# Rotary embedding from one projection with DMA-swapped rows, and block-diagonal keys in two GpSimd products per quarter

## The diff under test

In the first attention each group is projected once. ScalarE copies it from PSUM to `flat`, and issues two DMAs that write the even rows of `flat` to the odd rows of `swap` and the odd to the even. VectorE multiplies `flat` by cos, `swap` by a sine table whose sign alternates by row (made once at the start), and adds. TensorE projects a group one quarter sooner than before, and eight groups ahead of the loop where there were seven. In both attentions GpSimd makes `kbd` in two products per quarter, one for each half of the heads, with the four images as one more dimension. In the second attention the maximum and the subtraction read the scores from PSUM, the copy to `P` is gone, and TensorE waits for `s_shift` of four quarters before to write a score bank again.

```diff
@@ -194,7 +194,7 @@
         s3row = sb("s3row", [128, E], to=tok)
         b3row = sb("b3row", [128, E], to=tok)
         wa = [sb(f"wa{a}", [128, 2, 3 * E], to=tok) for a in range(2)]
-        wrot = sb("wrot", [128, 2, 2 * E], to=tok)
+        sign = sb("sign", [96, 1], to=tok)
         wp0 = [sb(f"wp0_{a}", [128, E], to=tok) for a in range(2)]
         wp1 = [sb(f"wp1_{a}", [65, E], to=tok) for a in range(2)]
 
@@ -226,6 +226,8 @@
         vrep = [sb(f"vrep{u}", [104, BI, E], to=att) for u in range(2)]
         qkT = [sb(f"qkT{u}", [96, 4, NTOK, BI], to=att) for u in range(2)]
         rope = [sb(f"rope{u}", [96, 2, NTOK, BI], to=att) for u in range(2)]
+        flat = [sb(f"flat{u}", [96, NTOK, BI], to=att) for u in range(2)]
+        swap = [sb(f"swap{u}", [96, NTOK, BI], to=att) for u in range(2)]
 
         NT = sb("NT", [128, 2, NTOK, NIMG], to=att)
         X = sb("X", [128, NTOK, E], to=att)
@@ -369,6 +371,8 @@
         qk_mm = sem("qk_mm")
         qk_out = sem("qk_out")
         qk_ready = sem("qk_ready")
+        swapped = [sem(f"swapped{u}") for u in range(2)]
+        rope_steps = sem("rope_steps")
         kbd_ready = sem("kbd_ready")
         s_mm = sem("s_mm")
         s_out = sem("s_out")
@@ -581,11 +585,10 @@
                         pool.wait_ge(qk_ready, 4 * (t + NITS * a + 1))
                     pool.wait_ge(s_mm, n + 1)
                     for h in range(2):
-                        for j in range(4):
-                            last = pool.tensor_tensor(
-                                kbd[sub % 2][:, h, j, :].rearrange("p (g k) -> p g k", g=6),
-                                bc(qkT[u][:, 2 + h, :, 4 * sub + j], 1, 6),
-                                bc(headmask[:], 2, NTOK), ALU.mult)
+                        keys4 = qkT[u][:, 2 + h, :, 4 * sub:4 * sub + 4].rearrange("p k j -> p j k")
+                        last = pool.tensor_tensor(
+                            kbd[sub % 2][:, h].rearrange("p j (g k) -> p j g k", g=6),
+                            bc(keys4, 2, 6), bc(bc(headmask[:], 1, 4), 3, NTOK), ALU.mult)
                     last.then_inc(kbd_ready, 1)
 
                 with pool.Fori(0, NITS // 2) as i:
@@ -721,7 +724,7 @@
 
             conv0(0, 0, 0)
             conv0(0, 1, 1)
-            pe.wait_ge(w_built, 2)
+            pe.wait_ge(w_built, 4)
             for k in range(2):
                 step(0, k)
             with pe.Fori(0, NSB - 1) as i:
@@ -787,21 +790,20 @@
 
                 def qk(t, m):
 
-                    for rot in range(2 if a == 0 else 1):
-                        q = 8 * t + 2 * m + rot if a == 0 else 8 * NITS + 4 * t + m
-                        w = wrot if rot else wa[a]
-                        pe.wait_ge(qk_out, q + 1)
-                        for h in range(2):
-                            last = pe.matmul(ps[0:96, (2 * m + rot if a == 0 else m) % 2, 0:NTOK * BI],
-                                             w[:, h, 96 * m:96 * m + 96],
-                                             NT[:, h, :, bass.ds(t * BI, BI)],
-                                             start=(h == 0), stop=(h == 1))
-                        last.then_inc(qk_mm, 1)
+                    q = 4 * (t + NITS * a) + m
+                    pe.wait_ge(qk_out, q + 1)
+                    for h in range(2):
+                        last = pe.matmul(ps[0:96, m % 2, 0:NTOK * BI], wa[a][:, h, 96 * m:96 * m + 96],
+                                         NT[:, h, :, bass.ds(t * BI, BI)], start=(h == 0), stop=(h == 1))
+                    last.then_inc(qk_mm, 1)
 
                 def scores(t, u, sub):
                     n = 4 * (t + NITS * a) + sub
                     pe.wait_ge(kbd_ready, n + 1)
-                    pe.wait_ge(s_out, n + 1)
+                    if a == 0:
+                        pe.wait_ge(s_out, n + 1)
+                    else:
+                        pe.wait_ge(s_shift, n - 3)
                     v = sub % 2
                     for j in range(4):
                         for h in range(2):
@@ -852,16 +854,18 @@
                             scores(t, u, sub + 2)
                         elif not final:
                             scores(t + 1, 1 - u, sub - 2)
-                        if sub == 0 and not final:
+                        if a == 0 and not (final or static_last(t)):
+                            qk(t + 2, sub)
+                        elif a == 1 and sub == 0 and not final:
                             qk(t + 1, 3)
-                        elif sub > 0 and not (final or static_last(t)):
+                        elif a == 1 and sub > 0 and not (final or static_last(t)):
                             qk(t + 2, sub - 1)
                         outputs(t, sub)
 
                 pe.wait_ge(tr_out, NQ * (a + 1))
                 pe.wait_ge(ones_set, 1)
                 values()
-                for m in range(7):
+                for m in range(7 if a else 8):
                     qk(m // 4, m % 4)
                 scores(0, 0, 0)
                 scores(0, 0, 1)
@@ -1075,11 +1079,21 @@
             def attention(a):
                 def qk_copy(t, u, m):
 
-                    act.wait_ge(qk_mm, 8 * NITS + 4 * t + m + 1)
-                    act.wait_ge(s_mm, 4 * (t + NITS * a) - 4 + 2)
-                    act.activation(qkT[u][:, m], ps[0:96, m % 2, 0:NTOK * BI], ACT.Identity).then_inc(qk_out, 1)
-                    act.wait_ge(qk_out, 8 * NITS + 4 * t + m + 1 + 2)
-                    act.sem_inc(qk_ready, 1)
+                    q = 4 * (t + NITS * a) + m
+                    act.wait_ge(qk_mm, q + 1)
+                    if a == 0:
+                        if not (isinstance(q, int) and q < 2):
+                            act.wait_ge(qk_ready, q - 1)
+                        act.activation(flat[m % 2][:], ps[0:96, m % 2, 0:NTOK * BI].rearrange("p (s i) -> p s i", i=BI),
+                                       ACT.Identity).then_inc(qk_out, 1)
+                        act.wait_ge(qk_out, q + 1 + 2)
+                        for side in range(2):
+                            act.dma_start(swap[m % 2][side:96:2], flat[m % 2][1 - side:96:2]).then_inc(swapped[m % 2], 16)
+                    else:
+                        act.wait_ge(s_mm, 4 * (t + NITS * a) - 4 + 2)
+                        act.activation(qkT[u][:, m], ps[0:96, m % 2, 0:NTOK * BI], ACT.Identity).then_inc(qk_out, 1)
+                        act.wait_ge(qk_out, q + 1 + 2)
+                        act.sem_inc(qk_ready, 1)
 
                 def exps(t, sub):
                     n = 4 * (t + NITS * a) + sub
@@ -1117,7 +1131,9 @@
                             values(i + u, 1 - u, 0)
                         if not (final and sub >= 2):
                             exps(t + (sub + 2) // 4, (sub + 2) % 4)
-                        if a == 1 and sub == 0 and not final:
+                        if a == 0 and not (final or static_last(t)):
+                            qk_copy(t + 2, u, sub)
+                        elif a == 1 and sub == 0 and not final:
                             qk_copy(t + 1, 1 - u, 3)
                         elif a == 1 and sub > 0 and not (final or static_last(t)):
                             qk_copy(t + 2, u, sub - 1)
@@ -1133,9 +1149,8 @@
                 act.wait_ge(tr_out, NQ * (a + 1))
                 act.wait_ge(ones_set, 1)
                 values_out()
-                if a == 1:
-                    for m in range(7):
-                        qk_copy(m // 4, m // 4, m % 4)
+                for m in range(7 if a else 8):
+                    qk_copy(m // 4, m // 4, m % 4)
                 exps(0, 0)
                 exps(0, 1)
                 values(0, 0, 0)
@@ -1229,13 +1244,13 @@
             dve.memset(ones[:], 1.0)
             for dy in range(2):
                 dve.tensor_tensor(w3[:, dy, :], w3[:, dy, :], s3row[:], ALU.mult)
-            for h in range(2):
-                src = wa[0][:, h, 0:2 * E].rearrange("p (n e) -> p n e", e=2)
-                dst = wrot[:, h, :].rearrange("p (n e) -> p n e", e=2)
-                dve.tensor_scalar(dst[:, :, 0], src[:, :, 1], -1.0, None, ALU.mult)
-                last = dve.tensor_copy(dst[:, :, 1], src[:, :, 0])
+            dve.tensor_reduce(sign[:], ident[0:96, 0:96].rearrange("p (n e) -> p e n", e=2)[:, 0, :], AX_X, ALU.add).then_inc(w_built, 1)
+            dve.wait_ge(w_built, 2)
+            dve.tensor_scalar(sign[:], sign[:], -2.0, 1.0, ALU.mult, ALU.add).then_inc(w_built, 1)
+            dve.wait_ge(w_built, 3)
+            last = dve.tensor_scalar(sin[:], sin[:], sign[:], None, ALU.mult)
             last.then_inc(w_built, 1)
-            dve.wait_ge(w_built, 2)
+            dve.wait_ge(w_built, 4)
             dve.sem_inc(pw_done, 6)
             dve.sem_inc(qk_out, 2)
             dve.sem_inc(s_out, 4)
@@ -1300,11 +1315,11 @@
             def attention(a):
                 def rotate(t, u, m):
 
-                    for rot in range(2):
```

(18 more changed lines are left out.)

## The program it belongs to

```python
def rotate_half(x):                     # pairs of channels (even, odd)
    return jnp.stack((-x[..., 1::2], x[..., ::2]), axis=-1).reshape(x.shape)

# first attention, causal
q, k, v = split(layernorm(h) @ W_attn + b_attn)
q = q * cos + rotate_half(q) * sin
k = k * cos + rotate_half(k) * sin
att = softmax(where(causal, q @ k.T * HD ** -0.5, -inf))
h = h + (att @ v) @ W_proj + b_proj

# second attention: no rotary embedding, no mask
q, k, v = split(layernorm(layernorm(h)) @ qkv_w.T + qkv_b)
x = x + softmax(q @ k.T * HD ** -0.5) @ v @ proj_w.T + proj_b
```

## Baseline

| | before |
|---|---|
| median of 3 runs | 1769.46 us |
| profiled execution | 1776.83 us, span 1775.0 us |
| busy, PE / DVE / ACT / POOL | 1414.4 / 1350.5 / 974.0 / 674.6 us |
| 930 to 1080 us (150 us, first attention), busy PE / DVE / ACT / POOL | 144.57 / 131.17 / 77.55 / 131.30 us, granted clock 0.95 |
| 1165 to 1310 us (145 us, second attention), busy PE / DVE / ACT / POOL | 126.16 / 94.28 / 94.42 / 137.41 us, granted clock 0.93 |

### Its profile

The page is one execution under the profiler, slowest core; times in us unless marked ns, Lnnn a source line. Parts: engine busy times, 40 slices in busy tenths (PEclk is TensorE's granted clock), DMA queues, the critical chain, the costliest instruction groups (busy, mean ns, idle before and its releaser), DMA issues.

```text
span 1775.0 us, 33744 instructions
## 1 busy us (share of the span) xinstructions
PE 1414.4 (80%) x11529; PEld 877.8 (49%) x11529; DVE 1350.5 (76%) x1738; ACT 974.0 (55%) x2013; POOL 674.6 (38%) x1031
## 2 busy tenths in 40 slices
PE   3778878897878888785699998489988119999995
PEld 1333433343333334342565557455578107888884
DVE  2999998999989998992738885737746407888884
ACT  1578776777677777783125554247642015555551
POOL 0232322232223223322328883059950742333333
PEclk9888988798888988896699996699966559999998
DMA  3343443344334433432052330044305332333333
GB/s 114 91 114 103 117 109 94 103 113 112 105 94 115 110 104 101 119 73 48 3 116 49 68 58 1 9 112 83 72 15 216 102 127 45 56 56 57 57 58 83
DMA packets 132436, 149.98 MB, mean 84 GB/s; under 512 B 19991, under 2 KB 117089, under 8 KB 132129
## 3 DMA queue, kind: packets, MB, share of 16 engines
q1 hardware_dynamic: 107777, 115.02, 24.2%
q0 software_dynamic: 24544, 33.41, 10.5%
HBM read 83.85 MB, written 23.66 MB: 61 GB/s over the span
## 4 chain that ended last, share of the span: by engine, by line
PE 40%; DVE 33%; POOL 11%; issue 8%; ACT 3%; DMA 2%; SPq 2%; POOLq 0%; DVEq 0%; ACTq 0%
DVE acc L1259 30%; POOL kbd L585 7%; PE ps L795 6%; PE ps L922 5%; PE ps L942 4%; PE ps L650 3%; POOL sorted_x L602 3%; PE ps L926 3%; PE ps L841 2%; PE ps L820 2%; PE ps L943 2%; PE ps L705 2%; PE ps L808 1%; PE ps L882 1%; PE ps L753 1%
## 5 line engine op out<-in xcount | busy, mean ns | idle before, releaser
L1259 DVE SCALAR_TENSOR_TENSOR acc<-g,wdw,acc 128x1936 f32<-128x1936 f32 (+1 forms) x320 | 741.6, 2326 | 38.4 <-ACT acc L973 28.4
L431 POOL DMA_DIRECT2D patches<-g x392 | 217.5, 589 | 607.7 <-ACT g L996 586.8
L585 POOL TENSOR_TENSOR kbd<-qkT,headmask 96x156 f32<-96x156 f32 x512 | 282.5, 588 | 146.7 <-ACTq L1082 87.9
L650 PE MATMUL ps<-xin,w 45*64 45x384 f32 x2880 | 256.1, 508 | 37.7 <-DMA xin<-in_windows_dram 29.8
L669 PE MATMUL ps<-acc,wpw 64*64 64x384 f32 x960 | 139.9, 653 | 130.7 <-ACT acc L981 111.9
L650 PEld LDWEIGHTS ps<-xin,w 45*64 45x64 f32 x2880 | 124.7, 139 | 162.7 <-issue 88.8
L968 ACT ACTIVATE g<-ps,sb 128x768 f32<-128x768 f32 x120 | 119.0, 992 | 124.0 <-PE ps L650 123.7
L617 POOL DMA_INDIRECT sums<-yt,dest x66 | 104.7, 1587 | 209.7 <-DVE yt L1466 176.8
L996 ACT ACTIVATE g<-ps,bpw 128x192 f32<-128x192 f32 x480 | 155.0, 442 | 16.1 <-PE ps L674 15.2
L687 PE MATMUL ps<-patches,w 96*64 96x432 f32 (+1 forms) x608 | 137.5, 523 | 15.1 <-DMA patches<-g 8.6
L669 PEld LDWEIGHTS ps<-acc,wpw 64*64 64x64 f32 x960 | 48.5, 180 | 204.1 <-issue 198.7
(11 more groups left out here) (146 smaller groups left out, 2193.0 us busy)
## 6 DMA issues: line engine op xcount, KB each, us to landing
xin<-in_windows_dram SPq DMA_DIRECT2D x160, 236.2 KB
patches<-g SPq DMA_DIRECT2D x392, 54.0 KB
patches<-g POOLq DMA_DIRECT2D x392, 54.0 KB, 3.0
vrep<-all_values SPq DMA_DIRECT2D x64, 312.0 KB
W<-in_W_dram SPq DMA_DIRECT2D x16, 576.0 KB, 11.5
xt<-sorted_x SPq DMA_DIRECT2D x33, 194.0 KB, 2.6
all_values<-XS SPq DMA_DIRECT2D x26, 192.0 KB, 2.0
b2e<-in_L_ffn_b_dram SPq DMA_DIRECT2D x33, 96.0 KB, 2.8
```

What stands on the lines that cost most here:

```text
L431: eng.dma_start(patches[k % 2][:, h, r, :], g3[k % 2][row0:row0 + C1, r // RH2, :, :]).then_inc((q_loaded if h else p_loaded)[k % 2], 16)
L585: last = pool.tensor_tensor(kbd[sub % 2][:, h, j, :].rearrange("p (g k) -> p g k", g=6), bc(qkT[u][:, 2 + h, :, 4 * sub + j], 1, 6), bc(he ...
L650: last = pe.matmul(rowsof(64 * h, 64, 4 * j + 2 * side, 2), w0[rows, dx, :], xin[k % 2][rows, h, 2 * j:2 * j + 2, dx * BI:dx * BI + ROW], ...
L1259: ins = dve.scalar_tensor_tensor(o, src, w, o, ALU.mult, ALU.add)
```

## On the chip

New time over old: 1.0107, so slower.

The changed kernel takes 1790.52 us (median of 8 runs, 1780.98 to 1794.68) against 1770.97 us for the kernel before on the same chips: a ratio of 1.0107, with a 95% interval of 1.0075 to 1.0139, so slower by 1.07%. The profiled execution took 1790.3 us, its span is 1788.5 us.

What follows compares the result with a forecast made beforehand. It took VectorE to bound the first attention and TensorE the second; -3 (first loop) + 3 (fill) - 14 (second attention) + 5 (longer products) = -9 us gave 1760 us, range 1742 to 1785.

Steps and rivals of the forecast that it cites:

- at most +0.23 us for each new SBUF product: First attention: VectorE's two products, reading SBUF instead of PSUM, add 0 to 0.23 us each, from the sum's 0.59 and 0.82.
- 4.9 to 5.35 us: First attention: VectorE alone sets the quarter, 5.23 - 0.34 + 2 x (0 to 0.23); -11 to +4 us in 32 quarters.
- 5 us for the whole run: First attention: longer GpSimd products may hold VectorE's SBUF operations longer, five of them per quarter instead of three; 5 us lost.
- -3 and +5: First attention's loop: -3 us taken for VectorE's new quarter, +5 us for longer GpSimd products holding VectorE at the port.
- The slower side that the prediction named: First attention: two long products each block VectorE about 0.9 us per quarter, +37 us against -14, 1792 us; slower's chance 0.19.
- its quarter of 6.4 us: First attention, slower case: the quarter grows to 6.4 us or so if each long product blocks VectorE about 0.9 us.
- one quarter lies between them and their use: First attention: ScalarE's copy and two DMA issues come one quarter ahead of their use; no time was put on them.
- 3 us forecast for its DMA round trips: Fill before the first attention's first quarter: now through DMA round trips, it costs some 3 us more.
- 14 us forecast: Second attention: TensorE no longer waits 0.43 us per quarter for GpSimd; 32 x 0.43 = 14 us saved.
- 3.9 forecast: Second attention: with six fewer GpSimd products saving about 1.1 us, TensorE sets the quarter at 3.9 us.
- Dropping the score copy: Second attention: it shortens only VectorE, which has slack there; no time was put on it.
- the 1.56 us of the second projection: First attention: the projection with rotated weights, 1.56 us a quarter, goes, leaving TensorE near 3.7 us.

## Afterwards

### Why the prediction was wrong

It forecast 1760 us (1742 to 1785), a little faster; the kernel takes 1790.5 us, 1.07% slower. The main cause, shown: in the first attention VectorE's cosine and sine products now read both operands from SBUF, in turn with GpSimd products four times as long, and their stalls fill VectorE. A block of 16 images takes 24.60 us instead of 20.95, which is 23.0 us more from the loop's first product of keys to its last, with VectorE busy 143.09 of 147.58 us. With ScalarE's copy and the swap left out and these two products reading PSUM, long products kept, the block took 20.43 us; with only the swap left out, 24.57 us, and there VectorE did not wait for the copy (one wait of 0.7 us in six blocks, for scores).

The step that failed is the size of the stall. The prediction took it from the rotary sum under the short products, 0.59 to 0.82 us, so at most +0.23 us for each new SBUF product, called VectorE's quarter (four images) 4.9 to 5.35 us, and put 5 us for the whole run, without a sum, on the longer products. Measured: a cosine or sine product that meets a long GpSimd product waits for its end and takes up to 1.95 us; under half-length products it takes up to 1.26 us, under short ones 0.94. VectorE's nine operations went from 4.88 to 6.25 us a quarter: cosine and sine product 0.34 and 0.33 us more on the mean, the rotary sum 0.43 and the product with the reciprocal 0.44 more, the subtraction 0.17 less. Not all of that shows in the time, because TensorE had set the pace before, busy 125.68 of 125.68 us in six blocks, and VectorE had waited 9.5 us for it: a quarter grew by 0.91 us, from 5.24 to 6.15. The forecast of +2 us for this loop (-3 and +5) became +23.0.

The slower side that the prediction named, long products that hold VectorE for about 0.9 us, is what happened in kind. That its 1792 us came so near is partly luck: its quarter of 6.4 us does not follow from 0.9 us on top of 4.9 to 5.35 (once gives 5.8 to 6.25, twice 6.7 to 7.15), its +37 us for the loop were 23.0, and it left out the fill.

The Trainium skill states the rule behind the stall in "SBUF — State Buffer", section "Who interferes with whom": "A DVE instruction with two SBUF inputs contends with a GpSimd instruction that reads SBUF". The traces agree: in the steady blocks the cosine and sine products took 0.57 to 0.59 us out of PSUM, however long GpSimd's products were, and 0.58 to 1.95 us out of SBUF.

The two halves of the change act together. Two long products with the old rotary embedding left the first attention's block at 20.98 us and made the kernel 1.15% faster (1749.84 us). Eight short products with the new embedding left it at 24.07 us (1783.3 us), because another limit stands beside the stalls: VectorE then waits 2.7 us a block for the third swap. The prediction's "one quarter lies between them and their use" held under the stalls (no wait for the swap in the steady blocks) and failed without them. With short products and no swap the block was 22.27 us.

The fill, from the end of the clearing to the first product of keys, was mis-sized: 3 us forecast for its DMA round trips, 11.0 measured. VectorE waits 14.95 us for the swaps of the first four groups, and with the DMAs left out the fill shrank from 51.2 to 35.9 us, 4.2 us less than before the change. The prediction gave neither a number of swaps to wait for nor a time for one: their second DMAs landed 4.5 to 8.3 us after issue, beside 2.5 MB of loads of values, where the median of the run is 2.1 us. Between the two attentions lie another 2.6 us, for which it had no term; that stretch took 87.0 to 92.8 us in the other runs.

The second attention was right: 14 us forecast, 16.5 measured. GpSimd's share of a quarter fell to 12.90 / 4 = 3.2 us and TensorE, busy 76.75 of 76.75 us over five blocks, sets the quarter at 3.84 us (3.9 forecast). Dropping the score copy was rightly given no time: with the old rotary embedding, two long products and the copy kept, a block took 15.42 us, against 15.35 in the changed kernel.

That TensorE loses the 1.56 us of the second projection a quarter was right and worth nothing while VectorE is full. Its granted clock fell from 1.00 to 0.80, a mean between the levels 2.4 and 1.2 GHz, as its busy time in the six blocks went from 125.68 of 125.68 to 115.33 of 147.58 us; with each projection made twice over the same result the clock rose to 0.93, and the block did not fall: 25.06 us. What is left open is how the 3.65 us a block divide exactly between stalls that overlap and the order of the loop, since each part taken away alone brought another wait. ScalarE's copy was never left out alone; that VectorE did not wait for it is all that the runs show.

### What to carry to other kernels

Where VectorE and GpSimd work side by side, count VectorE's operations with two SBUF operands before making GpSimd's instructions longer: here their stall went with the length of one GpSimd instruction (up to 0.94, 1.26 and 1.95 us for products of 0.51, 0.84 and 1.53 us), not with a mean taken under short ones. With one operand left in PSUM the same operation stayed at 0.58 us. When an engine's rows show 5.23 us of which 0.34 are idle, as VectorE's did, a change that only moves its operands is a change to an engine that is about to set the pace. And a DMA's landing is to be read where it will happen: in the fill, beside other loads, it took up to 8.3 us, some four times the median of the run.

### What the runs showed of the hardware

GpSimd's products took at the shortest 0.51 us for 156 elements, 0.84 us for 312 and 1.53 us for 624: about 2.2 ns an element and 0.16 us fixed. The Trainium skill's "GPSIMD Engine Reference" gives 2.6 cycles an element for a `tensor_tensor` in section 3.1 and a clock of 1.2 GHz in section 1, about 2.2 ns by estimate; the runs agree. The waiting goes both ways: GpSimd's long products took 1.79 us on the mean in the steady first attention, 0.26 us above the shortest. The two DMAs of a swap hold ScalarE's queue for 1.16 us, and they landed in 2.1 us at the median. Where they were issued within 7 us behind loads of values, 1.2 MB in a steady block, they took 3.0 to 8.3 us with short products and 4.6 to 5.4 us in the changed kernel; the traces show no exception in the steady blocks, and no run without the loads.
